# Attention scores by 32-row tiles that each own one half of one PSUM bank, with maxima and exponentials taken bank by bank

**Profile.** One profiled execution on the slowest core, in us unless ns is written; L12 is line 12 of the kernel. 1 busy time (PEld: TensorE's weight loads), 2 busy tenths in 40 slices (PEclk: granted clock), 3 DMA queues, 4 the chain that ended last, 5 costly groups with the idle time before them and its releaser, 6 DMA issues.

```text
span 185.9 us, 8294 instructions
## 1 busy us (share of the span) xinstructions
PE 170.1 (91%) x3166; PEld 121.5 (65%) x3166; DVE 150.7 (81%) x495; ACT 125.9 (68%) x361; POOL 98.5 (53%) x173
## 2 busy tenths in 40 slices
PE   6889988999989998899999889999999999898994
PEld 2465755665655664579996656677766676477993
DVE  5479989899999999979986787888889877868523
ACT  2846966676466445566888868876777777559860
POOL 5466566667876877233566644565445655224400
PEclk9999999999999999999999999999999999999999
DMA  5997000000000000000496000000000000000011
GB/s 124 364 401 225 5 5 5 5 4 7 5 5 7 4 9 2 8 6 7 121 209 125 5 7 3 8 7 5 5 7 5 4 9 5 5 7 4 28 30 55
DMA packets 9854, 8.61 MB, mean 46 GB/s; under 512 B 2964, under 2 KB 8520, under 8 KB 9816
## 3 DMA queue, kind: packets, MB, share of 16 engines
q1 hardware_dynamic: 9296, 7.96, 15.1%
q10 hardware_dynamic: 520, 0.13, 0.4%
HBM read 7.27 MB, written 0.56 MB: 42 GB/s over the span
## 4 chain that ended last, share of the span: by engine, by line
PE 53%; DVE 20%; issue 14%; DMA 7%; ACT 4%; SPq 1%; DVEq 0%; ACTq 0%
PE ST_ps L1017 10%; PE O_ps L906 10%; PE QK_ps L906 8%; PE ST_ps L1039 7%; PE ST_ps L906 7%; PE VY_ps L906 6%; DVE mk L775 4%; DMA ctxT<-in_ctxT 3%; DMA flat<-mx 3%; DVE turned L756 3%; ACT P L597 3%; DVE mx L785 2%; PE O_ps L1068 2%; DVE stats L709 2%; PE T_ps L939 2%
## 5 line engine op out<-in xcount | busy, mean ns | idle before, releaser
L440 POOL TENSOR_TENSOR QM<-qkT,const 128x512 f32<-128x512 f32 (+1 forms) x64 | 51.7, 830 | 44.4 <-ACT qkT L560 25.0
L597 ACT ACTIVATE P<-ST_ps 128x1024 f32<-128x1024 f32 x32 | 32.8, 1025 | 36.5 <-PE ST_ps L1039 36.5
L775 DVE TRANSPOSE_TENSOR_REDUCE mk<-ST_ps 128x32 f32<-128x1024 f32 x32 | 40.0, 1249 | 7.3 <-PE ST_ps L1017 6.8
L446 POOL TENSOR_TENSOR rstd<-var,minus_half 128x1 f32<-128x1 f32 x48 | 26.5, 551 | 28.7 <-DVE var L713 28.7
L906 PE MATMUL QK_ps<-xnT,w 128*128 128x128 f32 x224 | 32.0, 277 | 0.6 <-ACT hT L618 0.5
L906 PEld LDWEIGHTS QK_ps<-xnT,w 128*128 128x128 f32 x224 | 28.2, 192 | 1.3 <-issue 0.9
L1039 PE MATMUL ST_ps<-flat,negsel 128*128 128x512 f32 x64 | 23.4, 447 | 2.3 <-DMA flat<-mx 1.9
L541 ACT ACTIVATE xnT<-T_ps,mod_shift,mod_scale 128x64 f32<-128x64 f32 x72 | 25.3, 408 | 0.3 <-PE T_ps L939 0.2
L1017 PE MATMUL ST_ps<-QM,qkT 32*64 32x256 f32 x256 | 21.1, 398 | 2.7 <-ACT P L597 1.1
L906 PEld LDWEIGHTS O_ps<-VM,P 128*32 128x32 f32 x1536 | 15.5, 110 | 12.3 <-issue 12.3
L906 PE MATMUL O_ps<-VM,P 128*32 128x18 f32 x1536 | 17.6, 187 | 0.1
(11 more groups left out here) (94 smaller groups left out, 298.0 us busy)
## 6 DMA issues: line engine op xcount, KB each, us to landing
gate_rep<-gate_rows SPq DMA_DIRECT2D x4, 512.0 KB, 9.2
w<-in_w SPq DMA_DIRECT2D x2, 512.0 KB, 7.7
ctxT<-in_ctxT SPq DMA_DIRECT2D x1, 512.0 KB, 6.3
w<-in_w SPq DMA_DIRECT2D x2, 256.0 KB, 7.3
ctx<-in_ctx SPq DMA_DIRECT2D x1, 512.0 KB, 10.0
flat<-mx SPq DMA_DIRECT2D x32, 8.0 KB
out_x<-x SPq DMA_DIRECT2D x8, 64.0 KB, 1.5
w<-in_w SPq DMA_DIRECT2D x1, 448.0 KB, 5.6
```

The costliest lines, as they stand in the source:

```text
L440: nc.gpsimd.tensor_tensor(QM[:, a % 3, b, 0:heads], q, mask, ALU.mult).then_inc(qm_ready, 1)
L446: nc.gpsimd.tensor_tensor(rstd[:, g % 2:g % 2 + 1], var[:, g % 2:g % 2 + 1], minus_half[:], ALU.pow).then_inc(rstd_done, 1)
L597: nc.scalar.activation(P[:, a % 2].rearrange("p b h s -> p (b h s)"), ST_ps[:, 1024 * (a % 2):1024 * (a % 2) + 1024], ACT.Exp, scale=SCALE ...
L775: nc.vector.tensor_reduce(mk[:, a % 2], ST_ps[:, 1024 * (a % 2):1024 * (a % 2) + 1024].rearrange("p (j q) -> p q j", q=32), AX.X, ALU.max, ...
```

**Starting point.**

| | before |
|---|---|
| device time, median of 3 | 189.16 us (188.65 to 189.23) |
| profiled execution | 188.07 us, span 185.9 us |
| PE (matmul) | 170.1 us busy, 91% |
| DVE (VectorE) | 150.7 us busy, 81% |
| ACT (ScalarE) | 125.9 us busy, 68% |
| POOL (GpSimd) | 98.5 us busy, 53% |
| chain that ended last | PE 53%, DVE 20%, issue 14%, DMA 7%, ACT 4% |
| granted TensorE clock | full speed in every slice |

**Task.**

```python
# layer 0: SELF0, CROSS0, FFN0
q = _rope(q.reshape(B, L, N_HEADS, HEAD_DIM))
k = _rope(k.reshape(B, L, N_HEADS, HEAD_DIM))
scores = jnp.einsum('bqhd,bkhd->bhqk', q, k) * scale
w = jax.nn.softmax(scores, axis=-1)
out = jnp.einsum('bhqk,bkhd->bqhd', w, v)
# layer 1: SELF1, CROSS1, FFN1
q = q.reshape(B, N, NH, hd).transpose(0, 2, 1, 3)
attn_w = jax.nn.softmax(jnp.einsum('bhqd,bhkd->bhqk', q, k) * scale, axis=-1)
attn_out = jnp.einsum('bhqk,bhkd->bhqd', attn_w, v)
```

**Change tried.** All attention blocks take the scores in one way: eight matmuls of 32 rows and 256 columns. The half of the heads (32 rows within each 64) now picks the bank, the sequence b picks the 256 columns within it, and h2 picks the 64 partitions. QM holds 4 heads everywhere. The wait between the halves and the split of the plain scores around the transpose of the output are gone. Each of the two matmuls that subtract the maxima signals by itself, ScalarE exponentiates each bank in an instruction of its own, and the next scores wait for each bank's exponential by itself. The weighing waits for both.

```diff
-        QM = sb("QM", [128, 3, 2, 8, S])
+        QM = sb("QM", [128, 3, 2, 4, S])
-        P = sb("P", [128, 2, 2, 8, S])
+        P = sb("P", [128, 2, 2, 2, 4, S])
 # spread_q
-                mask, heads = (hp_mask, 8) if kind(g) in ROPE else (quarter_mask, 4)
                 for b in range(2):
-                    q = qkT[:, a % 3, 0, b, :].unsqueeze(1).broadcast_to([128, heads, S])
-                    nc.gpsimd.tensor_tensor(QM[:, a % 3, b, 0:heads], q, mask, ALU.mult).then_inc(qm_ready, 1)
+                    q = qkT[:, a % 3, 0, b, :].unsqueeze(1).broadcast_to([128, 4, S])
+                    nc.gpsimd.tensor_tensor(QM[:, a % 3, b], q, hp_mask, ALU.mult).then_inc(qm_ready, 1)
 # place_v, place_context_values, the ones of VM and ctx_VM
-                        at = 64 * half_of(h2, b)
+                        at = 64 * h2
 # exponentials
-                wait(act, st_done, a + 1)
                 wait(act, av_done, a - 1)
-                nc.scalar.activation(P[:, a % 2].rearrange("p b h s -> p (b h s)"),
-                                     ST_ps[:, 1024 * (a % 2):1024 * (a % 2) + 1024], ACT.Exp, scale=SCALE).then_inc(p_ready, 1)
+                for bank in range(2):
+                    at = 1024 * (a % 2) + 512 * bank
+                    wait(act, st_done, 2 * a + bank + 1)
+                    nc.scalar.activation(P[:, a % 2, bank].rearrange("p b h s -> p (b h s)"), ST_ps[:, at:at + 512],
+                                         ACT.Exp, scale=SCALE).then_inc(p_ready, 1)
 # scores (the two forms of before are taken out)
-                wait(pe, p_ready, a - 1)
...
                 for b in range(2):
                     wait(pe, qm_ready, 2 * a + b + 1)
+                    for bank, h2 in ((0, 0), (0, 1), (1, 0), (1, 1)):
+                        wait(pe, p_ready, 2 * (a - 2) + bank + 1)
+                        at, rows = 1024 * (a % 2) + 512 * bank + 256 * b, slice(64 * h2 + 32 * bank, 64 * h2 + 32 * bank + 32)
+                        i = nc.tensor.matmul(ST_ps[64 * h2:64 * h2 + 64, at:at + 256], keys[rows, b],
+                                             QM[rows, a % 3, b].rearrange("p h s -> p (h s)"),
+                                             start=b == 0, stop=True, skip_group_check=True)
                 i.then_inc(s_done, 1)
 # take_maxima
-                i.then_inc(st_done, 1)
+                    i.then_inc(st_done, 1)
 # weigh_values
-                wait(pe, p_ready, a + 1)
+                wait(pe, p_ready, 2 * a + 2)
-                        i = matmul(O_ps[...], P[:, a % 2, b, hp, queries], values[:, b, hp])
+                        i = matmul(O_ps[...], P[:, a % 2, hp // 4, b, hp % 4, queries], values[:, b, hp])
 # the loop of TensorE
-                if attn(t - 2) and kind(t - 2) not in ROPE:
-                    scores(t - 2, (0,))
                 if attn(t - 5):
                     turn_output(t - 5)
                 if attn(t - 2):
-                    scores(t - 2, (0, 1) if kind(t - 2) in ROPE else (1,))
+                    scores(t - 2)
```

More of the change, by code:

```diff
@@ L80 @@
 R_FB2, R_BP, R_BC, R_MB2, R_GA, R_GM, R_N = 0, 128, 256, 384, 512, 640, 768
-C_ID, C_COS, C_SIN, C_HP, C_HQ, C_N = 0, 128, 192, 256, 264, 268
+C_ID, C_COS, C_SIN, C_HP, C_N = 0, 128, 192, 256, 260
 F_SEL, F_PAIR, F_ONES, F_N = 0, 256, 1280, 1408
@@ L100, in _constants @@
     c[:, C_SIN:C_SIN + S] = sign * np.sin(ang).astype(np.float32).T[p % half]
-    c[p, C_HP + (p // HD) % 8] = 1.0
-    c[p, C_HQ + (p // HD) % 4] = 1.0
+    c[p, C_HP + (p // HD) % 4] = 1.0
     for c2 in range(2):
@@ L264, in build @@
         v_ready = sem("v_ready")
-        s_half_done = sem("s_half_done")
         s_done = sem("s_done")
@@ L326, in modulation_tile @@
             return VY_ps[:, 384:416] if k == 0 else O_ps[:, 256 + 32 * k:288 + 32 * k]
-        def half_of(head_half, b):
-            return (head_half + b) % 2
         MODS = {SELF0: 0, CROSS0: 1, FFN0: 2, SELF1: 3, FFN1: 4}
@@ L396, in _ @@
                 sp.wait_ge(mx_ready, 2 * a + 2)
-                wait(sp, st_done, a - 1)
+                wait(sp, st_done, 2 * (a - 1))
                 if a == 0:
@@ L416, in _ @@
                 for b in range(2):
-                    at = 64 * half_of(h2, b)
+                    at = 64 * h2
                     nc.gpsimd.memset(VM[at:at + 64, :, b, :, VC * h2 + HD:VC * h2 + VC], 1.0).then_inc(den_set, 1)
             pool.wait_ge(den_set, 4)
-            hp_mask = const[:, C_HP:C_HP + 8].unsqueeze(2).broadcast_to([128, 8, S])
-            quarter_mask = const[:, C_HQ:C_HQ + 4].unsqueeze(2).broadcast_to([128, 4, S])
+            hp_mask = const[:, C_HP:C_HP + 4].unsqueeze(2).broadcast_to([128, 4, S])
             def spread_q(g):
@@ L925, in rows @@
             def rows():
-                wait(pe, p_ready, attention_index(FFN0 * PAIRS))
+                wait(pe, p_ready, 2 * attention_index(FFN0 * PAIRS))
                 pe.wait_ge(loaded["mod"], 16)
@@ L990, in project_context, with scores @@
                 i.then_inc(ctx_v_done, 1)
-            def scores(g, halves=(0, 1)):
+            def scores(g):
                 a = attention_index(g)
-                wait(pe, p_ready, a - 1)
                 if a % 2 == 0:
@@ L1061, in weigh_values @@
                         queries = slice(32 * (part % 2), 32 * (part % 2) + 32)
-                        i = matmul(O_ps[32 * part:32 * part + 32, at:at + 2 * VC], P[:, a % 2, b, hp, queries], values[:, b, hp])
+                        i = matmul(O_ps[32 * part:32 * part + 32, at:at + 2 * VC], P[:, a % 2, hp // 4, b, hp % 4, queries], values[:, b, hp])
                 i.then_inc(av_done, 1)
@@ L1075, in first_product @@
                 if n % 2:
-                    wait(pe, p_ready, attention_index(g) - 1)
+                    wait(pe, p_ready, 2 * (attention_index(g) - 1))
                 else:
```

**After the run.** The kernel now needs 2.2% less time.

The changed kernel takes 184.82 us (184.69 to 184.89) against 189.16 us, 4.34 us less; the ratio is 0.9776, with a 95% interval of 0.9758 to 0.9793. Predicted were 186.2 us, with 183.6 to 188.9 as the range.

A forecast was written before the change was run, and what follows sets the result against it. The prediction took TensorE to set the plain steps, with the maxima's path by VectorE and DMA limiting the gain: 189.16 - 3.2 (plain steps) + 0.3 (rope blocks) = about 186.2 us, range 183.6 to 188.9.

The forecast's parts named there:

- Scores and transpose would shrink by 0.30 to 0.42 us a step on TensorE: Plain blocks: scores without a break and the transpose ahead take about 1.13 to 1.25 us a step, down from about 1.55.
- TensorE alone sets the plain steps, and the exponential in two parts ends about when the whole one did, so it counts for nothing: Plain steps of 3.97 us: TensorE only; the divided exponential starts about 0.3 us early and ends about when the 1.03 us one did.
- its chain: Plain step of 3.97 us, all TensorE: maxima, transposes, output, projection, first half of scores, transpose of the output, second half, weighing.
- Not all of TensorE's gain comes through; 0.2 us a step and 3.2 us in all, held by VectorE and the DMA of the maxima: Plain blocks: the maxima's path by VectorE and DMA leaves some 0.3 us slack, so 0.2 us a step for 16 items.
- The rope blocks would lose 0.3 us, through more fills: Rope blocks: eight short tiles for four long ones add a few hundredths to 1.02 us, partly hidden by VectorE; 0.3 us lost.
- that spreading: GpSimd's shorter spreading of the queries in the rope blocks: claimed to be off the chain, with no gain counted.

**Why the prediction was right in the time and wrong in its terms.**

The main cause of the 4.34 us (189.16 to 184.82) is that three things were done together. In the plain blocks the scores run as one unbroken group; the exponentials go bank by bank, so that TensorE hardly waits for one any more; and the scores have new tile places, with a shorter spreading of the queries by GpSimd in the rope blocks. With the division alone, on the old scores, the kernel took 188.81 us, which is no measurable change. With everything but the division it took 187.19 us. With everything but the unbroken order, the plain scores broken around the transpose of the output as before, it took 186.31 us, and 186.77 us with the old wait between the parts as well. Only all of it gives 184.82 us: on top of the rest, the division is worth 2.4 us and the absence of the break 1.5 us. The step of about 2 us from 188.81 to 186.77 us belongs to the new tile places and the shorter spreading together; which of them made it was not run and stays open.

- **Scores and transpose would shrink by 0.30 to 0.42 us a step on TensorE: right.** In the chain of a plain step they took 0.66, 0.26 and 0.59 us before and 0.11 and 1.02 us after, 0.38 us less.
- **TensorE alone sets the plain steps, and the exponential in two parts ends about when the whole one did, so it counts for nothing: this is the step that failed.** The statement about its end was nearly true: the first part begins 0.13 us before both maxima are subtracted, not 0.3, and ScalarE gets to its next instruction only 0.13 us earlier (1.56 against 1.69 us after the start of the maxima's subtraction). But with the new scores and one exponential per item TensorE's matmuls waited for it 4.7 us, in 11 cases, 2.0 us of that in 3 plain steps; divided, they wait 0.4 us in 2. The steps that project the first plain block also took 4.01 us against 3.85, since ScalarE's copy of the output, for which the weighing waits, comes 0.17 us later. The division measured 2.4 us in all, and zero was counted for it; not all of it is placed, as the steps behind these differ between two runs with one exponential. In the trace of before the signs were there: the weight loads of the plain scores waited 3.9 us, in 13 cases, for the exponential that still read their banks, and among the steps that project the first plain block the chain itself ran through it (1.03 us of ScalarE between the maxima and the scores). The prediction read its chain from a step that projects the second plain block, where the exponential ends at about the same moment as the projection and leaves no piece of its own. But a wait of the weight loads alone cost little: dividing the exponentials on the old scores ended it, and the time did not measurably move. The price appears once the scores are unbroken.
- **Not all of TensorE's gain comes through; 0.2 us a step and 3.2 us in all, held by VectorE and the DMA of the maxima: right in kind, and mis-sized.** With the break put back alone the kernel took 186.31 against 184.82 us, so the unbroken scores give 1.5 us on top of the rest, about 0.1 us an item. The whole change gives 0.15 us a step in the trace (2.24 us over 15 intervals), beside 0.43 us at the passage into these blocks. Three limits share the steps. While TensorE projects the first plain block a step is 3.85 us, with the break and without, because the weighing waits 0.33 us for ScalarE's copy of the output. Then come four steps of 3.6 to 3.8 us, 0.25 us shorter on average than with the break: here TensorE's work counts. Then come two of 4.2 and 4.6 us in which TensorE waits 0.3 and 0.7 us for the flat maxima, because VectorE is late. That VectorE is the limit there is borne out by leaving out one multiplication of 0.29 us of VectorE in each of 8 steps, which also let the sum behind it read PSUM and kept VectorE clear of GpSimd: the steps fell from 3.85 to 3.63 us and the time from 184.82 to 183.72 us. Putting ScalarE's copy of the output ahead of its other copies instead gave 185.68 us, no gain; TensorE then waited 1.0 us more for the flat maxima.
- **The rope blocks would lose 0.3 us, through more fills: wrong in sign.** Sixteen short records take the same 1.09 us as eight long ones. The 15 rope intervals are 0.60 us shorter. Of that, 0.36 us lie in the first two (21.10 to 29.87 us before, 21.27 to 29.68 after). The same gain stands in all runs with the four-head spreading and none with the eight-head one, which fits GpSimd's shorter work (1.19 against 2.05 us an item) as the pipeline fills; the prediction had called that spreading off the chain. It was not run by itself.

The sum came out within range in part by luck. Counted were 3.2 us gained by the unbroken scores, nothing by the division and 0.3 us lost in the rope blocks; measured were about 1.5 and 2.4 us gained, and 0.6 us gained in the rope blocks. The first error and the other two lie on opposite sides, and the gain is 1.4 us larger than forecast. Of the 4.34 us the two traces show 3.2 us; the rest is the profiled execution of the kernel before, which was faster than its median (188.07 against 189.16 us).

**What to carry to other kernels.**

A buffer that two engines hand back and forth has a price at its release, not only at its filling: look who waits for the engine that empties it before calling a stage bound by the engine that is busy. Weight loads that wait show where such a limit lies ready; here they cost nothing measurable until TensorE's own work had shrunk. A change that measures as nothing by itself (0.35 us here, within the noise) can be worth 2.4 us beside another, when the other uncovers the limit that it removes; undo changes one at a time from the finished form as well as adding them one at a time. And when a step has shrunk, the next limit may be an engine whose busy share was well below that of the first: VectorE, busy 85% before from 105 to 160 us, where TensorE was busy 96%, took back part of this gain.

**What the runs showed of the hardware that was not expected.**

VectorE and GpSimd take longer when they meet. While GpSimd spreads the queries (1.23 us for two instructions), VectorE's sum of two SBUF tensors took 0.51 to 0.56 us instead of 0.29, and its scaling of x into z took 0.63 instead of 0.34; the transposed maximum from PSUM stayed at 1.25 us throughout. GpSimd's own instructions lengthened little, up to 748 ns from a median of 614. The Trainium skill, on the page "SBUF — State Buffer", section "Who interferes with whom", says that a VectorE instruction with two SBUF inputs, or one in a mode that uses both ports, contends with GpSimd for the shared port. The trace agrees for the sum, which has two SBUF inputs and took 0.51 to 0.56 us; whether the scaling ran in such a mode no trace here shows. The 0.64 us of the scaling stand in the kernel before too, the 0.51 us of the sum do not. An estimate from these lengths: a mere shift in phase between the two engines is worth up to 0.5 us in a step here (0.22 to 0.27 us of the sum and 0.29 of the scaling).

The two exponentials of 512 columns have a mean of 594 ns each, 1,188 ns for the pair against 1,025 for the whole, yet the pair stands in the timeline with 1.08 us from start to end, so that the division costs 0.06 us of ScalarE's time.

Eight matmuls of 32 rows and 256 columns (16 records) took 1.09 us, the same as four of 64 rows and 512 columns (8 records). The two on rows 0 and 64, like the two on rows 32 and 96, write different partitions of one bank. The finer tiles cost nothing that the trace shows.
